# Local attention sums by 32-column products, one column tile per head of a group, with the softmax sums in a second product

### Which function is being tuned?

```python
H, KVH, HD, WIN = 16, 4, 8, 32          # 16 heads of 8, 4 groups of keys and values
def sdpa(q, k, v, mask):
    scores = jnp.where(mask, jnp.einsum('bhqd,bhkd->bhqk', q, k) / np.sqrt(HD), -1e30)
    return jnp.einsum('bhqk,bhkd->bhqd', jax.nn.softmax(scores, axis=-1), v)

def local_gqa_attn(x, wq, wk, wv, wo):
    # split into heads, rope, qk_norm, keys and values repeated for the 4 heads of a group
    diff = i[:, None] - i[None, :]
    return merge_heads(sdpa(q, k, v, (diff >= 0) & (diff < WIN))) @ wo

x = x + global_latent_attn(rmsnorm(x, norm1_w), ...)   # the same with a causal mask over all keys
x = x + local_gqa_attn(rmsnorm(x, norm2_w), ...)
x = layernorm(hidden + x)
x = layernorm(x + shared_expert(x) + top_2_of_8_experts(x))
```

### Which lines change?

The values of a block are now packed into 32 columns (8 for each group), and a block's product is made once for each of the four heads of a group (`r`), each into its own 32 partitions of the result, a column tile. A second set of products with a constant matrix `group_ones` in place of the values gives every row of the result its softmax sum in a second quarter of the bank. The result then has the layout that the projection reads, so VectorE takes a 128x128 reciprocal and one multiplication; the order of rows of `l_wo` is permuted on the host. The buffers `vd` shrink from 128 to 32 columns for each block, which drops the setting of ones in them; the fill buffers that lay over `vd` get memory of their own.

```diff
-BLOCK_ONES_AT = {-12: 0, 4: 1}
+BLOCK_ONES_AT = -12
...
+        local_inverse = [sb(f"local_inverse{p}", [P, P]) for p in range(2)]
...
-                        sp.dma_start(blocks[g * KEYS:(g + 1) * KEYS, of, :, g * VW:g * VW + HD],
+                        sp.dma_start(blocks[g * KEYS:(g + 1) * KEYS, of, :, g * HD:(g + 1) * HD],
                                      v_rows[of * KEYS:(of + 1) * KEYS, :, g * HD:(g + 1) * HD]).then_inc(values_out, 16)
...
-            def set_block_ones(p):
-
-                pool.wait_ge(blocks_zeroed, 2 * (p + 1))
-                pool.wait_ge(*newest[0])
+            def set_group_ones():
+
+                pool.memset(group_ones[:], 0.0).then_inc(cleared, 1)
+                pool.wait_ge(cleared, 1)
                 for g in range(GROUPS):
-                    pool.memset(vd[p][g * KEYS:(g + 1) * KEYS, :, g * VW + HD:g * VW + HD + 1], 1.0
-                                ).then_inc(cleared, 1)
-                pool.wait_ge(cleared, GROUPS * (p + 1))
+                    pool.memset(group_ones[g * KEYS:(g + 1) * KEYS, g * HD:(g + 1) * HD], 1.0).then_inc(cleared, 1)
+                pool.wait_ge(cleared, 1 + GROUPS)
...
+            def local_heads(q):
+
+                values, group_sums = (sums_bank(q)[:, n, :] for n in range(2))
+                dve.wait_ge(weighed, tile_weighed[q])
+                after(dve, heads_turned, q - 1)
+                dve.reciprocal(local_inverse[q % 2][:], group_sums).then_inc(sums_turned, 1)
+                dve.wait_ge(sums_turned, q + 1)
+                after(dve, y_ready, q - 1)
+                dve.tensor_tensor(ot[q % 2][:], values, local_inverse[q % 2][:], ALU.mult).then_inc(heads_turned, 1)
...
             def attend_sums(s):
-                if s in sums_at:
-                    turn_sums(sums_at[s])
-                    heads_of(sums_at[s])
+                if s not in sums_at:
+                    return
+                q = sums_at[s]
+                if tiles[q][0]:
+                    local_heads(q)
+                else:
+                    turn_sums(q)
+                    heads_of(q)
...
                     blocks = key_blocks(qt)
-                    for m, (kb, at_query, width, at_col) in enumerate(blocks):
-                        last = pe.matmul(bank[:, :, at_query:at_query + width], vd[b % 2][:, kb, :],
-                                         probs_at(n, at_col, REP * width).rearrange("p (r q) -> p r q", r=REP),
-                                         start=m == 0, stop=m == len(blocks) - 1)
+                    for sum_of in range(2):
+                        for m, (kb, at_query, width, at_col) in enumerate(blocks):
+                            of = group_ones[:] if sum_of else vd[b % 2][:, kb, :]
+                            for r in range(REP):
+                                last = pe.matmul(bank[r * VW:(r + 1) * VW, sum_of, at_query:at_query + width], of,
+                                                 probs_at(n, at_col + r * width, width), start=not sum_of and m == 0,
+                                                 stop=bool(sum_of) and m == len(blocks) - 1)
                     last.then_inc(weighed, 1)
...
-                vd=[both.enter_context(nc.sbuf_tensor(f"vd{p}", [P, BLOCKS_OF_KEYS, P], F32)) for p in range(2)])
+                vd=[both.enter_context(nc.sbuf_tensor(f"vd{p}", [P, BLOCKS_OF_KEYS, VW], F32)) for p in range(2)],
+                group_ones=both.enter_context(nc.sbuf_tensor("group_ones", [P, VW], F32)))
...
+    def by_head(wo):
+
+        return wo.reshape(GROUPS, REP, HD, D).transpose(1, 0, 2, 3).reshape(HEADS * HD, D)
```

More of the change, by code:

```diff
@@ L377, in attention_layers @@
     bank_of = [banks[tile] for tile in tiles]
+    globals_before = [sum(layer == 0 for layer, _, _ in tiles[:q]) for q in range(QTILES)]
     first_weighed = {q: first_step[tile] for q, tile in enumerate(tiles)}
@@ L499, in two @@
             return [sb(f"{name}{p}", shape, dt) for p in range(2)]
-        qs, ks, kd, va, vd = (st[k] for k in ("qs", "ks", "kd", "va", "vd"))
+        qs, ks, kd, va, vd, group_ones = (st[k] for k in ("qs", "ks", "kd", "va", "vd", "group_ones"))
         prob = sb("prob", [P, PROB_SLOTS * SLOT_COLS])
@@ L549, in attention_layers @@
         choice, half, weights = st["choice"], st["half"], st["weights"]
-        fill_gated_to = [vd[0][:, 4 * n:4 * n + 4, :].rearrange("p m d -> p (m d)") for n in range(FILL_BUFFERS)]
-        fill_up_to = [vd[0][:, 4 * n:4 * n + 4, :].rearrange("p m d -> p (m d)") for n in range(FILL_BUFFERS, 2 * FILL_BUFFERS)]
+        fill_gated_to = [sb(f"fill_gated{n}", [P, BANK])[:] for n in range(FILL_BUFFERS)]
+        fill_up_to = [sb(f"fill_up{n}", [P, BANK])[:] for n in range(FILL_BUFFERS)]
         fill_hidden_to = [kd[0][:, 8 * n:8 * n + 8, :].rearrange("p m d -> p (m d)").bitcast(F32) for n in range(FILL_BUFFERS)]
@@ L686, in send_values @@
                 if b < 2:
-                    sp.wait_ge(cleared, GROUPS * (b + 1))
+                    sp.wait_ge(blocks_zeroed, b + 1)
                 if b >= 2:
@@ L774, in spread_keys @@
                     pool.wait_ge(weighed, batch_weighed(1, b - 2))
+                else:
+                    pool.wait_ge(blocks_zeroed, 2 + b + 1)
                 pool.wait_ge(*newest[0])
@@ L895, in attend @@
                     set_ones(ONES_AT[s])
-                if s in BLOCK_ONES_AT:
-                    set_block_ones(BLOCK_ONES_AT[s])
+                if s == BLOCK_ONES_AT:
+                    set_group_ones()
                 if s == ROUTE_CONSTANTS_AT:
@@ L959, in fill_gated @@
                 act.wait_ge(fill_gates, n + 1)
-                if not n:
-                    act.wait_ge(weighed, batch_weighed(1, 2))
                 after(act, fill_hiddens, n - FILL_BUFFERS + 1)
@@ L1089, in turn_sums @@
                 dve.wait_ge(weighed, tile_weighed[q])
-                after(dve, heads_ready, q)
+                after(dve, heads_ready, globals_before[q])
                 dve.transpose(sums[:].rearrange("p r b v -> p (r b v)"), sums_bank(q).rearrange("p r q -> p (r q)")
@@ L1098, in heads_of @@
                 dve.reciprocal(inverse, sums[:, :, :, HD]).then_inc(inverses, 1)
-                dve.wait_ge(inverses, q + 1)
+                dve.wait_ge(inverses, globals_before[q] + 1)
                 after(dve, heads_turned, q)
@@ L1103, in heads_of @@
                                   ALU.mult).then_inc(heads_ready, 1)
-                dve.wait_ge(heads_ready, q + 1)
+                dve.wait_ge(heads_ready, globals_before[q] + 1)
                 after(dve, y_ready, q - 1)
                 dve.transpose(ot[q % 2][:], on[:].rearrange("p b r d -> p (b r d)")).then_inc(heads_turned, 1)
+            def local_heads(q):
[6 more added lines that the diff above has]
+                dve.tensor_tensor(ot[q % 2][:], values, local_inverse[q % 2][:], ALU.mult).then_inc(heads_turned, 1)
             def add_tokens(q):
@@ L1191, in _ @@
             side_free = [None] * SIDES
-            open_tiles = []
+            open_tiles, weighed_locals = [], []
             def warm(*place):
@@ L1333, in weigh @@
                 if layer:
+                    if not weighed_locals:
+                        pe.wait_ge(cleared, 1 + GROUPS)
+                    weighed_locals.append(q)
                     blocks = key_blocks(qt)
-                    for m, (kb, at_query, width, at_col) in enumerate(blocks):
-                        last = pe.matmul(bank[:, :, at_query:at_query + width], vd[b % 2][:, kb, :],
-                                         probs_at(n, at_col, REP * width).rearrange("p (r q) -> p r q", r=REP),
-                                         start=m == 0, stop=m == len(blocks) - 1)
+                    for sum_of in range(2):
[5 more added lines that the diff above has]
+                                                 stop=bool(sum_of) and m == len(blocks) - 1)
                     last.then_inc(weighed, 1)
@@ L2042 @@
         "g_kv_up": np.concatenate([a["g_k_up"], a["g_v_up"]], axis=1), "g_wo": a["g_wo"],
-        "l_wqkv": np.concatenate([by_turn(a["l_wq"]), a["l_wk"], a["l_wv"]], axis=1), "l_wo": a["l_wo"],
+        "l_wqkv": np.concatenate([by_turn(a["l_wq"]), a["l_wk"], a["l_wv"]], axis=1), "l_wo": by_head(a["l_wo"]),
         "cos_g": cos_g, "sin_g": sin_g, "cos_l": cos_l, "sin_l": sin_l,
```

### Where does the old version spend its time?

One profiled execution on the slowest core, in us unless ns is written; L12 is line 12 of the kernel. 1 busy time (PEld: TensorE's weight loads), 2 busy tenths in 40 slices (PEclk: granted clock), 3 DMA queues, 4 the chain that ended last, 5 costly groups with the idle time before them and its releaser, 6 DMA issues. The chain is left out here.

```text
span 693.7 us, 12429 instructions
## 1 busy us (share of the span) xinstructions
PE 606.7 (87%) x3994; PEld 326.9 (47%) x3994; DVE 487.4 (70%) x1332; ACT 430.6 (62%) x597; POOL 375.9 (54%) x430
## 2 busy tenths in 40 slices
PE   2588999999999999999999979999979999999940
PEld 1233333244454245454343434457767777667840
DVE  3656787877887488977679796588746686336773
ACT  4676988777867976667875756644613644434433
POOL 3558555646345554433424677723773557777822
PEclk9999999999999999999999999999989999999985
DMA  9335205950000000000000011100032231435152
GB/s 259 151 126 188 65 1 160 312 161 2 0 7 1 1 18 4 16 5 17 16 1 6 17 32 39 45 16 4 10 97 53 79 83 58 117 105 183 57 182 61
DMA packets 56558, 47.76 MB, mean 69 GB/s; under 512 B 27392, under 2 KB 53664, under 8 KB 55840
## 3 DMA queue, kind: packets, MB, share of 16 engines
q1 hardware_dynamic: 45408, 35.63, 17.8%
q0 software_dynamic: 4352, 9.05, 3.8%
q10 hardware_dynamic: 6736, 2.30, 1.3%
HBM read 35.29 MB, written 28.98 MB: 93 GB/s over the span
## 5 line engine op out<-in xcount | busy, mean ns | idle before, releaser
L942 ACT ACTIVATE prob<-ps_s 128x1024 f32<-128x1024 f32 x320 | 308.4, 1024 | 103.2 <-PE ps_s L1300 70.5
L1342 PE MATMUL ps_v<-prob,va 128*32 128x512 f32 x1152 | 151.7, 609 | 1.5 <-POOL prob L830 1.3
L1300 PE MATMUL ps_s<-qs,ks 32*128 32x512 f16 x576 | 99.2, 390 | 21.9 <-ACT prob L942 13.9
L1585 POOL DMA_INDIRECT y_rows<-y,to_row x72 | 70.3, 976 | 39.9 <-DVE y L1706 21.9
L1300 PEld LDWEIGHTS ps_s<-qs,ks 32*128 32x128 f16 x576 | 24.5, 91 | 131.0 <-ACT prob L942 87.2
L830 POOL TENSOR_SCALAR_AFFINE_SELECT prob<-prob 128x1024 f32<-128x1024 f32 x64 | 68.8, 1094 | 22.9 <-ACT prob L942 22.7
L1091 DVE STREAM_TRANSPOSE sums<-ps_v 128x512 f32<-128x512 f32 x62 | 44.8, 723 | 47.8 <-PE ps_v L1336 27.1
L1618 ACT ACTIVATE gated<-ps_gu 128x512 f32<-128x512 f32 x46 | 27.5, 597 | 78.7 <-PE ps_gu L1813 62.4
L1813 PE MATMUL ps_gu<-weights,rows_t 128*128 x144 | 68.1, 595 | 0.0
L1336 PE MATMUL ps_v<-prob,vd 128*128 128x256 f32 (+1 forms) x292 | 60.2, 355 | 4.5 <-DVE marked L1112 3.8
L1336 PEld LDWEIGHTS ps_v<-prob,vd 128*128 128x128 f32 x292 | 50.0, 194 | 16.0 <-DVE prob L1119 7.6
(11 more groups left out here) (229 smaller groups left out, 1049.6 us busy)
## 6 DMA issues: line engine op xcount, KB each, us to landing
x_rows<-in_blank SPq DMA_DIRECT2D x8, 2112.0 KB, 12.6
rows<-x_rows SPq DMA_DIRECT2D x72, 66.0 KB, 2.0
chosen_y<-y_rows SPq DMA_DIRECT2D x8, 512.0 KB, 5.3
weights<-in_weights SPq DMA_DIRECT2D x1, 3456.0 KB, 13.7
vd<-v_rows SPq DMA_DIRECT2D x128, 4.0 KB
out<-result ACTq DMA_DIRECT2D x8, 256.0 KB, 2.2
marked<-in_hidden SPq DMA_DIRECT2D x3, 512.0 KB, 5.5
r_in<-in_hidden SPq DMA_DIRECT2D x6, 256.0 KB, 2.9
```

The costliest lines, as they stand in the source:

```text
L942: act.activation(probs_at(n, 0, SLOT_COLS), scores_at(n, 0, SLOT_COLS), ACT.Exp, scale=HD ** -0.5 / GAIN ** 2).then_inc(exped, 1)
L1300: last = pe.matmul(scores_at(n, j * BANK, BANK).rearrange("p (r q) -> p r q", r=REP), ks[b % QUERY_BATCHES][rows, kt * P:(kt + 1) * P], qs ...
L1342: last = pe.matmul(bank[g * VW:(g + 1) * VW, :, :], va[b % VALUE_BATCHES][:, kt, g, :], probs_at(n + g // 2, g % 2 * BANK, BANK).rearrange ...
L1585: pool.indirect_dma_start(y_rows, bass.IndirectOffsetOnAxis(ap=to_row[:, m, t:t + 1], axis=0), y[m][:, t, :], None).then_inc(y_sent[half_o ...
```

### How fast was the old version?

| | |
|---|---|
| median of 3 runs | 699.59 us (695.7 to 701.11) |
| span of the profiled execution | 693.7 us (no other time of that execution is recorded) |
| TensorE (PE) busy | 606.7 us, 87% |
| VectorE (DVE) busy | 487.4 us, 70% |
| ScalarE (ACT) busy | 430.6 us, 62% |
| GpSimd (POOL) busy | 375.9 us, 54% |
| PE, DVE and ACT busy in the 40 us from 200 to 240 | 38.02, 28.34, 31.64 us |
| products of the local weighted sums (L1336), 128x256 / 128x128 | 47.5 / 17.8 us |
| zeroing of the two `vd` buffers (L926) | 7.2 us |

### What was expected?

TensorE was taken to set the pace where local tiles are weighed (busy 38.02 of 40 us). Saving 0.6 us a tile, 19 us for 32 tiles, two thirds counted (13 us), gave 686 us, 666 to 715 in 8 of 10 cases.

### What happened to the run time?

The kernel now needs 2.4% less time.

The changed kernel takes 683.39 us (median of 4 runs, 681.41 to 684.44) against 699.9 us beside it: ratio 0.9761, 95% interval 0.9729 to 0.9793. It is faster by 16.5 us.

What follows compares the result with a forecast made beforehand.

Steps and rivals of the forecast that it cites:

- TensorE's time for a local tile: Local tiles on TensorE: five products take 2.01 us before; 80 short records across four column tiles should take 1.4 us.
- the saving of a tile: Local tile on TensorE: 1.4 us in place of 2.01 us, saving 0.6 us a tile, 19 us for 32 tiles.
- The 20 ns a load: Weight loads of a local tile on TensorE: 80 would take 1.6 us at that pace if they hid the products.
- The share that reaches the end: TensorE's saving over 32 local tiles: two thirds lie on the path, 13 us of 19 us.
- VectorE's part: VectorE's work on each local tile: some 0.3 us less, off the path except at the last four tiles.
- The strongest way to the other side: Short products follow each other across column tiles: 3.05 us a tile, kernel near 733 us; slower by over 1% with 0.23.

### Why was the prediction right, and which of its terms were off?

**The main cause is TensorE's time for a local tile.** The prediction said that the 80 short records would be quicker than the ten long ones, as each of four column tiles side by side has only 512 columns to take. They are: 1.13 us in place of 2.01 us. With four idle products put in front of every local tile, which bring its time on TensorE back to 1.91 us and leave the rest of the change in place, the kernel took 695.61 us (0.9943 of the kernel before, interval 0.9915 to 0.9971), so about 13 us of the gain of 16.5 us went with it (10 to 16 us with both intervals). Where the remaining 2 to 6 us come from was not settled; VectorE's shorter work may be part of it or all.

**The time was predicted as 686 us and is 683.39 us; the saving of a tile was mis-sized.** The prediction took 0.6 us a tile from a time of 1.4 us, between a floor of 1.06 us (the same columns in one global weighing) and 1.6 us (80 loads at 20 ns). Measured are 0.88 us between the ends of a tile's products and 0.98 us between their start and the next work: the tile lies at the floor. The 20 ns a load were read from eight loads that together cover 0.16 us; 40 loads cover only 0.56 us, 14 ns each, and they lie under the products. One load lasts 110 ns, so a stretch of eight that overlap, divided by eight, counts the length of the last one as if it were pace.

**The share that reaches the end was mis-sized the other way.** Two thirds were counted, 13 us of 19 us. Measured, 32 tiles at 0.98 us are about 31 us, and 14.3 us of span were won (16.5 us between the medians), about half. That a larger saving (31 us in place of 19 us) and a smaller share came out near the predicted 13 us is luck. Until the last exponential of attention the lead over the kernel before rises by 26.5 us, in the main by 0.8 to 1.0 us at each local tile, and falls by 11.3 us; 4.45 us of the rise come where the kernel before itself waits 2.31 us in front of a local tile and its granted clock falls (0.83 over 10 us; 1.00 is full speed). The largest loss is 4.35 us at 420 us: TensorE arrives earlier, but GpSimd still works off four scattered sends that stand ahead of a mask in its order, so TensorE waits 3.42 us, and the granted clock then is 0.66 from 420 to 430 us. With those four sends put behind the mask the wait is gone, the clock is 1.00 there, the span is 673.2 us in place of 679.4 us, and the kernel takes 0.9708 of the time before in place of 0.9761. Smaller losses are of the same kind: at 219 us TensorE waits 1.06 us for a local tile's heads, because VectorE makes the next tokens' parts first.

**VectorE's part was put off the path, and the runs bear that out only in part.** The prediction put 0.3 us less for each tile off the path, but for the last four tiles. Measured from the start to the end of a tile's work on VectorE it is 0.40 us less (1.28 us in place of 1.68 us). With a multiplication added that puts half of it back (1.48 us), the kernel takes 0.9778 of the time before in place of 0.9761, a difference of 1.2 us that the intervals do not tell from nothing or from 4 us. With a second reciprocal added (2.09 us) it takes 697.49 us, 0.9973 of the time before, and nearly the whole gain is gone. No run has the former 1.68 us, so how much of TensorE's saving would be left with it is open: VectorE's shorter work may have been needed for part of the gain, though it did not make most of it, as with TensorE's time put back only 2 to 6 us stay.

**The strongest way to the other side was real and did not happen.** The prediction priced products that follow each other at 3.05 us a tile and 733 us. With the order of the loops turned, so that neighbouring products share a column tile, a tile takes 3.20 us and the kernel 722.62 us. The 3.05 us were half of the pace of eight transposes, a guess, and lie so near by luck. It is the place of the loop over the four heads, innermost or not, that decides between a gain of 2.4% and a loss of 3.6% (a single run).

**A term was missing, with a small effect here.** More records need more instructions: the instruction queue carries 0.82 MB in place of 0.54 MB. Behind the last exponential, where four local tiles follow each other closely, TensorE stands still for 2.2 and 0.9 us inside a tile's products, until 1.36 and 1.25 us after a packet of instructions has landed, as in this line of the changed kernel's timeline:

```profile
489.17 0.28 PE L1358 MATMUL ps_v<-prob,vd 128*32 128x32 f32 x10 [2.16 <-issue]
```

On these four tiles the kernel won nothing and lost 0.95 us; how much of that the two gaps make is not shown. With all products made twice the gaps became 25.4 us, and the kernel took 729.34 us.

By the section Instruction Overhead of the Trainium skill's page TensorEngine Tiling (Array Packing), each matmul has an overhead of about 60 cycles, so that tiles should not be taken from a dimension that is already small; at 2.4 GHz that is 25 ns, and an estimate from this figure is 2.0 us for 80 records, no gain at all. The trace does not agree with that sum: across four column tiles records of 32 and 64 columns came 12 ns apart (80 in 0.95 us), and the measurement decides. Within one column tile records of 64 columns started 56 ns apart and of 32 columns 31 to 32 ns, 0.9 to 1.0 ns a column, against 216 ns and 0.84 ns a column for the 256 columns of the kernel before. So the columns of one column tile nearly make the whole time, and the shortness of a record adds little.

### What carries over to other kernels?

Short products can be worth many records if neighbours in the order go to different column tiles; put the loop over the column tiles innermost, and price the whole by the columns that one tile streams, not by the records. Then look at who was just in time before: half of a saving on a busy engine can vanish in waits for engines with idle time on average, and moving a few of their instructions gives part of it back. To put back one engine's time in an experiment, use few long instructions, since many short ones bring a cost of their own; then read from the trace how much longer the work has become, since an added instruction can overlap the next (0.21 us here for one of 0.29 us).

### What did the runs show of the hardware?

- Within one column tile records of 64 columns started 56 ns apart and of 32 columns 31 to 32 ns; in different column tiles records started 6 to 7 ns apart. The same 80 records took 40 ns each with neighbours in one column tile and 12 ns each across four.
- TensorE can run dry of instructions. With 160 records back to back for each tile, 16 gaps of up to 2.0 us came to 25.4 us, each ending 1.28 to 1.53 us after a packet of instructions had landed, and the instruction queue moved 70 packets of 16 KB against 33 before the change. The section Instruction fetch mechanics of the Trainium skill's page Runtime: NRT & Kernel Launch says that instructions are fetched in blocks of 16 KiB and that this is mostly hidden. The size agrees with the packets (1.15 MB in 70); the trains of short products here are a case where it is not hidden.
- With a wait of TensorE of 3.42 us the granted clock was 0.66 over 10 us, with one of 2.27 us in another run 0.67, with one of 2.31 us in the kernel before 0.83. Not each such wait came with a fall: around the 2.16 us gap at 487 us in the changed kernel it was 1.00 from 487 to 497 us. Where it fell, the loss was larger than the wait: 3.42 us of idle time took 4.35 us of lead, as the eight products behind it took 1.94 us in place of 1.07 us.
- On VectorE two 128x128 instructions in a row overlap a little: behind a multiplication of 0.29 us the next one started after 0.21 us, behind a reciprocal of 0.95 us after 0.87 us.
